# Expert weights that load during the delta stage: four transfers of 2 KB rows per unit in place of one of 8 KB rows

### Which function is being tuned?

```python
x = x + mamba(_layernorm(x))          # selective scan, d_inner 512, d_state 16
x = x + moe(_layernorm(x))            # 32 experts
x = x + delta_rule(_layernorm(x))     # 8 heads, chunks of 32
x = x + moe(_layernorm(x))            # the same experts and weights again

# moe, b = batch element, e = expert
probs = softmax(einsum('bsd,ed->bse', x, gate_w) + gate_b, axis=tokens)
vals, idx = top_k(probs, 8)                       # per expert, 8 tokens
merged = sum_k(x[idx] * vals)                     # (b, 32, 256)
h = gelu(einsum('bei,eih->beh', [merged, 1], w1)) # w1: 32 x 257 x 1024
o = einsum('bej,ejo->beo', [h, 1], w2)            # w2: 32 x 1025 x 256
out = zeros_like(x).at[b, idx].add(o * vals)
```

### What was edited?

For layer 1 the first `LENT` = 7 units, those that load during the delta stage, are put in the plan as `PARTS` = 4 transfers each. Every transfer takes a quarter of the columns of all 128 partitions and both experts, 512 KB in rows of 2 KB. The bytes, the slots, the order and the waits are as before; the slot's semaphore counts 64 per unit and no longer 16.

```diff
                         counts[slot] += 16 * PARTS
                         arrives[slot] = [(self.loaded[slot], counts[slot])]
                         self.loads[0].append([(unit, slot, freed, self.loaded[slot], part, PARTS) for part in range(PARTS)])
+                    elif layer and len(self.loads[layer]) < LENT:
+
+                        counts[slot] += 16 * PARTS
+                        arrives[slot] = [(self.loaded[slot], counts[slot])]
+                        self.loads[layer].append([(unit, slot, freed, self.loaded[slot], part, PARTS) for part in range(PARTS)])
                     elif after == 2 * layer * GROUPS:
```

### What did one profiled run look like?

How to read it: one execution, slowest core, us unless ns; L and a number is a source line. 1 busy time by engine, 2 the same in 40 slices (tenths; PEclk the granted TensorE clock), 3 DMA queues, 4 the chain that set the end, 5 groups by cost and what they waited for, 6 DMA issues and landing times. The chain is left out here.

```text
span 608.6 us, 10190 instructions; the slowest of 8 cores (599.7 to 608.6 us)
## 1 busy us (share of the span) xinstructions
PE 448.5 (74%) x4443; PEld 220.0 (36%) x4443; DVE 224.3 (37%) x332; ACT 146.2 (24%) x253; POOL 131.2 (22%) x147
## 2 busy tenths in 40 slices
PE   5991365645999995475798995875989998553797
PEld 5430000000475331121355474674666332211253
DVE  2537999999941000000004839521243000000000
ACT  1655544443221010000012657110022101000010
POOL 0007566767310000000004714910001000000000
PEclk8885556556789999777799998797599999777799
DMA  5977898424459999999972030089907999999992
GB/s 136 305 149 195 296 316 264 139 76 166 153 212 332 323 348 342 339 337 340 343 260 55 18 72 2 1 289 320 363 3 281 289 364 339 348 335 327 352 345 107
DMA packets 42460, 145.77 MB, mean 240 GB/s; under 512 B 12560, under 2 KB 15184, under 8 KB 28592
## 3 DMA queue, kind: packets, MB, share of 16 engines
q1 hardware_dynamic: 42416, 145.12, 73.1%
HBM read 141.90 MB, written 3.21 MB: 238 GB/s over the span
## 5 line engine op out<-in xcount | busy, mean ns | idle before, releaser
L634 PE MATMUL psum<-ring,sel 128*32 128x512 f32 x128 | 53.3, 926 | 55.2 <-DVE ring L563 55.2
L381 POOL TENSOR_TENSOR ring<-expert_slot 128x1024 f32<-128x1024 f32 x32 | 75.6, 2367 | 82.6 <-DMA expert_slot<-bc_scratch 45.5
L928 PE MATMUL psum<-expert_slot,moe_merged 128*1 128x512 f32 x512 | 66.1, 662 | 31.8 <-DMA expert_slot<-in_w 31.8
L178 PE MATMUL psum<-ident 128*128 128x128 f32 x459 | 72.8, 310 | 8.7 <-PEq L67 3.6
L551 DVE TENSOR_TENSOR_SCAN psum<-psum,ring 128x1024 f32<-128x1024 f32 x32 | 73.1, 2284 | 5.2 <-POOL ring L381 5.2
L973 PE MATMUL psum<-expert_slot,moe_hidden_t 128*1 128x256 f32 x768 | 59.7, 434 | 17.4 <-DMA expert_slot<-in_w 16.8
L797 ACT ACTIVATE moe_xln_then_hidden<-psum 128x1024 f32<-128x1024 f32 x16 | 16.4, 1025 | 213.1 <-PE psum L928 197.5
L178 PEld LDWEIGHTS psum<-ident 128*128 128x128 f32 x459 | 58.6, 159 | 16.7 <-issue 11.5
L847 DVE COPY moe_hidden_t<-psum 128x32 f32<-128x32 f32 x16 | 3.1, 192 | 142.2 <-PE psum L955 142.2
L852 DVE COPY moe_route_t_then_o<-psum 128x256 f32<-128x256 f32 x16 | 6.8, 425 | 115.4 <-PE psum L973 115.4
L973 PEld LDWEIGHTS psum<-expert_slot,moe_hidden_t 128*1 128x1 f32 x768 | 22.8, 93 | 55.2 <-issue 33.3
(11 more groups left out here) (239 smaller groups left out, 517.5 us busy)
## 6 DMA issues: line engine op xcount, KB each, us to landing
expert_slot<-in_w SPq DMA_DIRECT2D x46, 2048.0 KB, 28.1
moe_expert_slot<-in_w SPq DMA_DIRECT2D x8, 2048.0 KB, 25.6
expert_slot<-in_w SPq DMA_DIRECT2D x28, 512.0 KB, 13.1
expert_slot<-dx_scratch SPq DMA_DIRECT2D x28, 128.0 KB, 3.7
expert_slot<-delta_scratch SPq DMA_DIRECT2D x28, 128.0 KB, 4.0
ring<-in_W_inT SPq DMA_DIRECT2D x2, 512.0 KB, 8.2
expert_slot<-bc_scratch SPq DMA_DIRECT2D x4, 256.0 KB, 9.0
c_rep<-bc_scratch SPq DMA_DIRECT2D x4, 256.0 KB, 9.8
```

The source lines that it names most:

```text
L178: nc.tensor.transpose(bank[:, 0:P], ident[:, :], ident[:, :])
L381: nc.gpsimd.tensor_tensor(ring[k % RING][:, :, :], dx_rep[u % 2][:, :, :], free_bcast(b_rep[:, g, :], 1, 2), ALU.mult).then_inc(S["bx_read ...
L634: ins = nc.tensor.matmul(YB[t % 2][rows, :], sel[:, :], ring[k % RING][:, i, :], start=False, stop=(k % NG == NG - 1), skip_group_check=True)
L928: ins = nc.tensor.matmul(h_banks[c][j * EQ:j * EQ + 1, :], merged[:, t, e:e + 1], weights.expert(layer, n, 0, j)[:, t, c * BANK:(c + 1) * ...
```

### How fast was the old version?

| quantity (slowest core, core 3) | value |
|---|---|
| time of the kernel, median of 3 | 609.53 us |
| span of the profiled execution | 608.6 us (cores: 599.7 to 608.6) |
| TensorE busy | 448.5 us, 74% |
| DMA traffic | 145.77 MB, mean 240 GB/s |
| instruction queue q8 | 35 packets, 0.57 MB, on the same 16 DMA engines |
| delta stage | from about 330 to about 457 us |
| the seven units in it | first issued at 395.0 us, last at 424.3 us |
| DMA engines 396 to 440 us | 95.2% busy with the weight queue, 333 GB/s |
| DMA engines 446 to 456 us | idle |
| last moe stage, first weight load | issued at 457.5 us |
| DMA engines 500 to 550 us | 99% busy, 340 GB/s |

### Faster or slower?

The edit cost 0.68% of the run time.

The changed kernel took 614.5 us, median of 20 runs (609.98 to 617.68), against 610.06 us for the kernel before, measured in turns with it on the same chips. The ratio is 1.0068, 95% interval 1.0054 to 1.0082: slower by about 4 us.

What follows compares the result with a forecast made beforehand. TensorE was taken to set the pace where the change acts, with transfers only disturbing it. Gaps 6 us plus clock 2 us minus slower transfers 1 us gave 7 us, so 602.5 us, between 595.5 and 609.5 us.

Steps and rivals of the forecast that it cites:

- TensorE's gaps there come from the transfers, as late instructions: Delta stage: TensorE idles 11.9 us in three gaps, read as instruction packets queued behind 8 KB rows on the DMA engines.
- a gap shrinks with the row, 11.9 us to 3 us: Delta stage: instruction packets wait behind a fixed number of rows, so quarter rows return 8.9 us, 6 us of it kept.
- 2 us of clock on top: Delta stage: granted clock after the gaps was 0.52 against 1.00; 2 us gained from clock that no longer falls.
- the transfers end 5 us later, at little cost: Delta stage: seven units at 295 GB/s end near 446 us, not 441, before the 457.5 us load; costs perhaps 1 us.
- The forecast's own way to the other side: Delta stage: waits go by bytes, no gap shrinks, one more of 3 to 4 us, 613 us; chance of slower 0.10.
- the issues cost nothing on SyncE: SyncE queue: 21 more issues of about 0.4 us each, on a queue that is waiting anyway.
- what happens in the delta stage reaches the end: Last stage: its chain of weight transfers starts when the stage starts, so all of a delta-stage gain moves forward.

### Why was the prediction wrong?

The main cause of the outcome, as far as the traces show it: weights in 2 KB rows move slower through full DMA engines, 292 and 296 GB/s in two traces of the changed kernel against 328 GB/s in both traces of the kernel before. The engines are full until 49 to 50 us after the first issue, not 45 us. As long as these transfers last, TensorE gets its instructions late. It met more such gaps: 4.9 per core and not 3.8, 13.6 to 14.2 us in all and not 12.0 to 12.5 us. The stretch from the first weight transfer of the delta stage to that of the last stage grew from 62.0 to 62.3 us to 63.4 to 63.6 us, and with it the start of the last stage's weight stream.

- **That TensorE's gaps there come from the transfers, as late instructions: right.** With the seven units cut to 64 KB each, the gaps fell to 2.8 us per core, the stretch to 46.0 us, and one run took 595.7 us against 610.4 us. All 311 gaps over 1 us in the nine traces ended 0.8 to 1.7 us after a 16 KB instruction packet had landed.

- **That a gap shrinks with the row, 11.9 us to 3 us, and 2 us of clock on top: wrong, and this is the step that failed.** It took an instruction's wait as a number of rows. In the first 36 us, where the gaps of before lie, they came to 11.2 and 10.6 us per core before and to 10.3 and 10.2 us with rows a quarter as long: some 0.7 us back and not 8.9 us. The average gap over 1 us went from 3.2 us to 2.8 us. From one instruction packet to the next it took 6.8 to 6.9 us with 8 KB rows and 6.6 us with 2 KB rows, while the weight rows moved in between rose from 295 to about 1020; with 1 KB rows it was 6.8 us and 1908 rows. The clock gave nothing back either: its mean over the stretch was 0.82 in both traces before and 0.84 and 0.81 after. With 8 KB rows over half of the partitions, at 223 GB/s, the packets came every 8.9 us and a gap lasted 4.5 us. The bytes moved in between were 1.8 to 2.3 MB in all of these, so bytes fit far better than rows; what sets the wait exactly stays open.

- **That the transfers end 5 us later, at little cost: the size was right, the price was not.** The forecast took 295 GB/s and 50 us, and 292 to 296 GB/s and 49 to 50 us of full engines were measured, with the last transfer landing 7 us later than before. It then compared only with the start of the next stage and charged 1 us. But TensorE is at work all through those microseconds. The gaps that end later than 42 us after the first issue came to 0.6 and 0.1 us per core before and to 2.1 and 2.3 us with the change, more than what the earlier ones gave back. The forecast's own way to the other side, gaps that don't go by rows and one more gap per core, ending at 613 us, is the direction that came, at 614.5 us. But the gaps added 1.5 us and not the 3 to 4 us named, so that the totals lie so close is in part luck.

- **That the issues cost nothing on SyncE: open.** They were put at 0.4 us; on core 1 their median was 1.2 us, and SyncE started the last one 42.7 us after the first, where it had been 29.9 us. That it was "waiting anyway" no longer held. The DMA engines stayed full all the same, at a share of 0.98 to 1.02 from 5 to 45 us after the first issue, so the late issues can have lengthened only the end of the transfers. With 28 transfers of 4 KB rows the median was 0.57 us and the kernel still took 1.0031 of the time, so this lateness is not needed for a loss, but how much of the change's loss it carries was not isolated.

- **That what happens in the delta stage reaches the end: right.** With the same bytes in transfers over half of the partitions this stretch was longer by 17.3 us and the kernel by 17 us; with the weights left out it was shorter by 16 us and the kernel by 15 us.

Rows against number of transfers: two transfers a unit with 8 KB rows took 0.9993 of the time before (0.9973 to 1.0013), four with 4 KB rows 1.0031 (1.0015 to 1.0047), four with 2 KB rows 1.0068 (1.0054 to 1.0082), eight with 1 KB rows 1.0102 (1.0054 to 1.0149). At the same 28 transfers of 512 KB the step from 4 KB to 2 KB rows makes about half of the loss. The other 0.3% lies between two 8 KB transfers and four 4 KB ones, which differ in both; it isn't divided.

The Trainium skill, "DMA: Bandwidth & Descriptors", section "Why small descriptors are slow (HBM only)", puts a fixed cost of about 3 cycles on each packet and 32 bytes of metadata on each DMA operation. The trace agrees in kind: with all 16 engines full, 8 KB took 0.40 us of an engine in one row (8192 B x 16 / 328 GB/s) and 0.45 us in four (at 292), some 16 ns for each added row. In size the trace shows more than the page's figures give. By an estimate from them a 2 KB row carries some 6% of overhead (3 in 67 cycles, and 32 in 2048 bytes) and an 8 KB row between 1 and 2%, which makes the rate 4 to 5% lower; measured were 10 to 11%, and the measurement decides. What makes up the rest was not sought.

What stays open: where the whole of the 4 us lies. Both traced executions of the changed kernel were short ones, 610.0 and 611.9 us against a median of 614.5 us. They show 1.1 to 1.6 us more in the delta stage, and 0.6 to 1.1 us more in the last stage; the latter isn't resolved, since the run with two 8 KB transfers had a last stage as long (149.6 us) at no loss of time. Together the two parts are 2.2 us longer than before. These two executions are short because they reached the delta stage's first weight transfer early, at 387.5 and 387.9 us against 390.0 and 389.0 us before (mean of the cores), ahead of anything that the change touches. The rest of the 4 us is seen only in the times, with the mean of the cores up by 3.7 us, and in no trace. Nor does a single trace rank small differences: with 4 KB rows the delta stretch was 63.3 us, as with 2 KB rows, where the times are 0.37% apart.

### What carries over to other kernels?

Where another engine is disturbed by full DMA queues, count how long the queues stay full before cutting transfers up: here a finer cut changed each wait little, slowed the transfers, and so more waits were met. To see whether idle times with no named cause are late instructions, set their ends beside the landings of the instruction packets. A transfer that lands before it is needed isn't free if something runs on the path while it streams. Cut a large load along a dimension that keeps its rows long and its partitions all in; here one transfer per expert did that and cost nothing, while 2 KB rows cost 0.7% and half of the partitions 2.9%.

### What did the runs show of the hardware?

- Transfers over 64 of the 128 partitions with 8 KB rows moved 223 GB/s with the 16 DMA engines at full share; over all 128 partitions with the same rows it was 328 to 331 GB/s. The cause was not sought.
- While weight transfers kept the 16 DMA engines full, TensorE's 16 KB instruction packets came every 6.8 to 6.9 us with 8 KB rows, and every 3.8 us with the weights left out, in a stretch that takes nine of them. The packet itself took 0.9 us of its engine in the median with the weights over all partitions and 1.0 us without them, so the delay lies before its start. TensorE resumed 0.8 to 1.7 us after a landing.
- Between two such packets 1.8 to 2.3 MB of weights moved, in rows of 8, 4, 2 or 1 KB, over 128 or 64 partitions, while the number of rows went from 294 to 1908.
- An issue of SyncE took 0.39 us in the median with 7 transfers of 8 KB rows and 1.2 us, at most 4.2 us, with 28 of 2 KB rows (core 1). With 28 of 4 KB rows it took 0.57 us, at most 0.94 us. So it is not the number of issues alone that holds it. The number of rows doesn't explain it alone either: with 28 transfers of 64 rows each, over half of the partitions, it was 0.58 us, and with 56 of 1 KB rows 0.66 us.
- Seven weight units of 2 MB that nobody waits for in the delta stage still cost it 16 of its 62 us, and in part through the clock: TensorE, busy for 45.3 of 62.3 us with gaps in between, was granted 0.82 on average, between 1.2 and 2.4 GHz, in the kernel before, and 0.99 (nearly always 2.4 GHz) with the weights left out, when it was busy for 38.2 of 46.0 us.
